# First context attention: keys and values three batches ahead, and the second turning and queries beside the first batch

**Trace summary.** How to read it: one execution, slowest core, us unless ns; L and a number is a source line. 1 busy time by engine, 2 the same in 40 slices (tenths; PEclk the granted TensorE clock), 3 DMA queues, 4 the chain that set the end, 5 groups by cost and what they waited for, 6 DMA issues and landing times. The chain is left out here.

```text
span 901.3 us, 19146 instructions
## 1 busy us (share of the span) xinstructions
PE 763.8 (85%) x7000; PEld 510.4 (57%) x7000; DVE 569.3 (63%) x1295; ACT 428.8 (48%) x1281; POOL 314.9 (35%) x379
## 2 busy tenths in 40 slices
PE   5999999698799999967777299999388886777996
PEld 4788888445333333345456288888267774365334
DVE  3565555539699999976796533222578776455474
ACT  3656666462565664234365100000367883655572
POOL 2111120027577888721350440100554432233002
PEclk9899999897799999998897599999679997989899
DMA  8011530000020000000001046542456310000001
GB/s 260 18 43 53 191 108 1 2 1 1 24 71 0 1 1 1 0 1 1 1 2 48 24 132 195 181 135 76 140 164 218 105 42 1 1 3 3 0 1 49
DMA packets 44893, 51.79 MB, mean 57 GB/s; under 512 B 7072, under 2 KB 40832, under 8 KB 44544
## 3 DMA queue, kind: packets, MB, share of 16 engines
q1 hardware_dynamic: 40256, 43.48, 15.5%
q0 software_dynamic: 1536, 4.20, 1.6%
q10 hardware_dynamic: 3008, 2.88, 0.9%
HBM read 45.31 MB, written 5.24 MB: 56 GB/s over the span
## 5 line engine op out<-in xcount | busy, mean ns | idle before, releaser
L968 PE MATMUL r_u_ps<-r_t_in,l_same_head 128*128 128x512 f32 x124 | 69.5, 643 | 1.4 <-DVE r_t_in L892 0.2
L1362 ACT ACTIVATE a_prob<-a_s_ps,a_negmax 128x256 f32<-128x256 f32 x128 | 59.1, 485 | 19.5 <-DVE a_negmax L1418 19.5
L936 POOL TENSOR_TENSOR r_q_in<-r_state,rec_q 128x512 f32<-128x512 f32 x62 | 68.0, 1097 | 0.0
L1737 ACT ACTIVATE a_prob<-a_s_ps,a_negmax 128x256 f32<-128x256 f32 x128 | 58.6, 482 | 19.4 <-DVE a_negmax L1773 18.4
L2334 PE MATMUL m_h_ps<-m_rowsT,l_w 128*128 128x256 f32 x256 | 58.7, 390 | 0.0
L1424 DVE COPY a_probT<-a_w_ps 128x512 f32<-128x512 f32 x48 | 31.5, 688 | 38.9 <-PE a_w_ps L1283 38.9
L1773 DVE TENSOR_REDUCE a_negmax<-a_s_ps 128x2 f32<-128x512 f32 x64 | 41.2, 684 | 22.6 <-PE a_s_ps L1653 19.7
L2334 PEld LDWEIGHTS m_h_ps<-m_rowsT,l_w 128*128 128x128 f32 x256 | 50.3, 197 | 7.2
L2345 PE MATMUL m_y_ps<-l_w,m_hidden 128*128 128x256 f32 x240 | 53.9, 379 | 0.0
L2380 ACT ACTIVATE m_rowsT<-m_xt_ps,l_B_s,l_B_g 128x256 f32<-128x256 f32 x16 | 8.2, 560 | 93.3 <-PE m_xt_ps L2322 86.7
L2248 DVE TENSOR_SCALAR m_hidden<-m_h_ps,l_b 128x256 f32<-128x256 f32 x64 | 28.0, 480 | 37.9 <-PE m_h_ps L2334 37.9
(11 more groups left out here) (388 smaller groups left out, 1881.5 us busy)
## 6 DMA issues: line engine op xcount, KB each, us to landing
l_w<-in_B_w SPq DMA_DIRECT2D x16, 1024.0 KB, 5.8
a_ctxT<-in_ctxT SPq DMA_DIRECT2D x31, 256.0 KB, 2.8
a_ctx<-in_ctx SPq DMA_DIRECT2D x16, 256.0 KB, 2.8
expert_out<-m_y ACTq DMA_DIRECT2D x7, 256.0 KB, 5.7
all_X<-in_x SPq DMA_DIRECT2D x4, 256.0 KB, 5.2
l_b<-in_B_b SPq DMA_DIRECT2D x1, 1024.0 KB, 5.3
all_xnT<-own_rows SPq DMA_DIRECT2D x1, 1024.0 KB, 6.5
routed_rows<-ffn_xn SPq DMA_DIRECT2D x8, 128.0 KB, 1.8
```

The lines of the kernel that those rows point to most:

```text
L936: ins = nc.gpsimd.tensor_tensor(q_in[i % 2][m][:, :, :, :], twice(state[i % 2][m]), steps("q", 2 * i - 1, 2, m), ALU.mult)
L968: nc.tensor.matmul(u_ps[m][:, :, :, :], same_head[:, :], t_in[m][:, :, :, :], start=False, stop=True).then_inc(u_mm[m], 1)
L1362: ins = nc.scalar.activation(prob[n % 2][:, r, m, :], s_ps[r][:, m, :], ACT.Exp, bias=negmax[n % 2][:, r, m:m + 1], accum_out=den[n % 2][: ...
L1737: ins = nc.scalar.activation(prob[n % 2][:, r, m, :], s_ps[r][:, m, :], ACT.Exp, bias=negmax[n % 2][:, r, m:m + 1], accum_out=den[n % 2][: ...
```

**Old kernel.**

| | before |
|---|---|
| time, median of 3 runs | 900.33 us (899.58 to 900.87) |
| the profiled execution's own time | 903.07 us |
| its span in the profile | 901.3 us |
| mean granted TensorE clock | 0.922 of full |
| TensorE matmul busy | 763.8 us, 85% |
| VectorE busy | 569.3 us, 63% |
| ScalarE busy | 428.8 us, 48% |
| GpSimd busy | 314.9 us, 35% |

**Reference program.**

```python
def _L0_xattn_ref(values, keys, queries, Wv, Wk, Wq, Wo, bo):
    v = (values @ Wv.T).reshape(N, -1, H, D)
    k = (keys @ Wk.T).reshape(N, -1, H, D)
    q = (queries @ Wq.T).reshape(N, -1, H, D)
    energy = jnp.einsum('nqhd,nkhd->nhqk', q, k)
    attn = jax.nn.softmax(energy / jnp.sqrt(jnp.float32(E)), axis=3)
    out = jnp.einsum('nhql,nlhd->nqhd', attn, v).reshape(N, -1, H * D)
    return out @ Wo.T + bo
```

**Patch.** There are three buffers of keys and values in place of two (`AHEAD = 3`), and keys and values of batch n + 3 are computed in the turn of batch n. Keys of batch 2 come before the first scores, values of batch 2 and the turning of chunk 1 after them, and the queries of chunk 1 between the second and third transposes of batch 0. ScalarE's reads of them stand between its exponentials of batch 0. Chunks 2 and 3 stay at batches 5 and 9.

```diff
+    AHEAD = 3
+    TURNED_BESIDE = {4 * c - 3: c for c in range(2, NT // 2)}
...
-        keysT = [sc.sb(f"keysT{j}", [P, KD, S]) for j in range(2)]
+        keysT = [sc.sb(f"keysT{j}", [P, KD, S]) for j in range(AHEAD)]
-        vals = [sc.sb(f"vals{j}", [P, 2, 2, 8, 32]) for j in range(2)]
+        vals = [sc.sb(f"vals{j}", [P, 2, 2, 8, 32]) for j in range(AHEAD)]
...
-        uses += projections(0) + turning(0) + projections(1) + querying(0)
+        uses += projections(0) + turning(0) + projections(1) + querying(0) + projections(2) + turning(1)
...
+                if r == 1 and n == 0:
+                    uses += querying(1)
...
-            uses += projections(n + 2)
+            uses += projections(n + AHEAD)
...
# TensorE
                 query(0)
+                keys_of(2)
                 scores(0)
+                values_of(2)
+                turn(1)
                 for n in range(B):
-                    ahead = n // 4 + 1 if n % 4 == 1 and n // 4 + 1 < CH else None
+                    ahead = TURNED_BESIDE.get(n)
                     for r in range(4):
                         transposes(n, r)
                         if r == 1 and n % 2 == 0 and n > 0:
                             output(n // 2 - 1)
+                        if r == 1 and n == 0:
+                            query(1)
                         if r == 1 and ahead is not None:
                             turn(ahead)
                     if n + 1 < B:
                         scores(n + 1)
                     if ahead is not None:
                         query(ahead)
-                    if n + 2 < B:
-                        keys_of(n + 2)
+                    if n + AHEAD < B:
+                        keys_of(n + AHEAD)
                     values(n)
-                    if n + 2 < B:
-                        values_of(n + 2)
+                    if n + AHEAD < B:
+                        values_of(n + AHEAD)
...
# ScalarE
                 take_query(0)
-                for r in range(4):
-                    exps(0, r)
+                take_keys(2)
+                exps(0, 0)
+                take_values(2)
+                exps(0, 1)
+                take_turned(1)
+                exps(0, 2)
+                exps(0, 3)
+                take_query(1)
...
-                    if n + 2 < B:
-                        take_keys(n + 2)
+                    if n + AHEAD < B:
+                        take_keys(n + AHEAD)
...
-                    if n + 2 < B:
-                        take_values(n + 2)
+                    if n + AHEAD < B:
+                        take_values(n + AHEAD)
```

More of the change, by code:

```diff
@@ L1138, in querying, with transposing @@
             return [(("q", c), (query_taken, ONE + c + 1))]
-        uses += projections(0) + turning(0) + projections(1) + querying(0)
+        def transposing(n, r):
+            return [((n, r), transposed(n, r))]
+        uses += projections(0) + turning(0) + projections(1) + querying(0) + projections(2) + turning(1)
         for n in range(B):
             for r in range(4):
-                uses.append(((n, r), transposed(n, r)))
+                uses += transposing(n, r)
                 if r == 1 and n % 2 == 0 and n > 0:
                     uses.append((("out", n // 2 - 1), (x_added, ONE + n // 2)))
[L1146 to L1149, removed]
-            uses += projections(n + 2)
+                if r == 1 and n == 0:
+                    uses += querying(1)
+                if r == 1 and n in TURNED_BESIDE:
+                    uses += turning(TURNED_BESIDE[n])
+            if n in TURNED_BESIDE:
+                uses += querying(TURNED_BESIDE[n])
+            uses += projections(n + AHEAD)
         uses.append((("out", NT - 1), (x_added, ONE + NT)))
@@ L1203, in spread_out @@
                                             half[:, :].unsqueeze(1).to_broadcast([P, 4 * KD, 2 * HD]), ALU.mult).then_inc(spread_ready, 1)
-                for j in range(2):
+                for j in range(AHEAD):
                     nc.gpsimd.memset(vals[j][:, :, :, :, :], 0.0).then_inc(zeroed, 1)
@@ L1269, in scores @@
                         pe.wait_ge(exp_done, ONE + 4 * n)
-                    keys = keysT[n % len(keysT)]
+                    keys = keysT[n % AHEAD]
                     for m in range(KD):
@@ L1296, in values @@
                                 for r in range(4):
-                                    nc.tensor.matmul(o_ps[32 * r:32 * r + 32, 0, 2 * m + j, :], vals[n % 2][:, e, c, 4 * m + r, :],
+                                    nc.tensor.matmul(o_ps[32 * r:32 * r + 32, 0, 2 * m + j, :], vals[n % AHEAD][:, e, c, 4 * m + r, :],
                                                      probT[n % 2][:, r, m, c, e * T:(e + 1) * T], start=(e == c == 0), stop=(e == c == 1))
@@ L1342, in take_keys @@
                     act.wait_ge(k_mm, ONE + n + 1)
-                    if n >= 2:
-                        act.wait_ge(s_mm, ONE + 4 * (n - 1))
-                    nc.scalar.activation(keysT[n % 2][:, :, :], bank(("k", n))[:, :].rearrange("p (m s) -> p m s", m=KD), ACT.Copy).then_inc(k_ready, 1)
+                    if n >= AHEAD:
+                        act.wait_ge(s_mm, ONE + 4 * (n - AHEAD + 1))
+                    nc.scalar.activation(keysT[n % AHEAD][:, :, :], bank(("k", n))[:, :].rearrange("p (m s) -> p m s", m=KD), ACT.Copy).then_inc(k_ready, 1)
                 def take_values(n):
                     act.wait_ge(v_mm, ONE + n + 1)
-                    if n < 2:
-                        act.wait_ge(zeroed, ONE + 2)
+                    if n < AHEAD:
+                        act.wait_ge(zeroed, ONE + AHEAD)
                     else:
-                        act.wait_ge(pv_mm, ONE + n - 1)
+                        act.wait_ge(pv_mm, ONE + n - AHEAD + 1)
                     for e in range(2):
-                        nc.scalar.activation(vals[n % 2][:, e, :, :, e * HD:(e + 1) * HD].rearrange("p c i d -> p (c i) d"),
+                        nc.scalar.activation(vals[n % AHEAD][:, e, :, :, e * HD:(e + 1) * HD].rearrange("p c i d -> p (c i) d"),
                                              bank(("v", n))[:, :].rearrange("p (i e d) -> p i e d", e=2, d=HD)[:, :, e, :], ACT.Copy).then_inc(v_ready, 1)
```

**Estimate beforehand.** TensorE was taken to set the pace in the stage's steady state and to wait at its two ends; -6.2 + 1.8 - 0.4 + 1.3 = -3.5 us gave 896.9 us, range 894.8 to 899.8.

**After the run.** New time over old: 0.9956, so close to no change.

| | before | after |
|---|---|---|
| time, median of 12 runs each | 901.07 us | 897.08 us |
| ratio, 95% interval | | 0.9956 (0.9947 to 0.9964) |
| span of the profiled execution | 901.3 us | 895.6 us |
| its own time | 903.07 us | 897.43 us |
| mean granted TensorE clock | 0.922 | 0.92 |

What follows compares the result with a forecast made beforehand.

Steps and rivals of the forecast that it cites:

- The amount moved: Loop of this stage: three sets of 1.9 us plus 0.5 us of turning leave it, 6.2 us less.
- What comes back as waiting at the end: End of the stage: one more batch without projections takes 6.7 us, so 1.3 us turn into waiting.
- The clock: Start of the stage: with the gaps filled TensorE's granted clock stays full, saving 0.4 us on the second scores.
- ScalarE sets the pace of the transposes anyway: First batch: ScalarE paces the transposes, so the full clock was counted only for the second scores, 0.4 us.
- The delay of the second scores: First batch: added values, turning, queries and ScalarE copies put the second scores, at 27.59 us before, 1.8 us later.
- The way to slower that was named: Before the second scores: clock halves anyway, added work costs about 7 us, not 1.8; time near 902.5 us; slower 0.09.
- The stages behind only shift: Behind this stage: the later stages only move in time, with no term of their own in the sum.

**Why the time fell by 4 us, and how the prediction's steps fared.**

The main cause: about 6.2 us of TensorE's work (one batch's keys and values, one turning, one query set) was moved out of the loop of this stage to its start. In the loop TensorE has next to no idle time (busy 19.8 to 20.0 us of every 20 between 30 and 150 us); at the start it stood idle 2.71 us before the first scores and 1.89 us before the first transposes. Measured in the traces, 5.78 us came off between the second scores and the next stage; 1.21 us of that was paid back between first and second scores and 1.06 us before the first scores, so the next stage starts 3.51 us earlier (172.20 to 168.69 us). The whole kernel went from 901.07 to 897.08 us, 3.2 to 4.8 us less. That it is the moved work, in these gaps, was shown by runs: with keys and values alone the next stage started 2.00 us earlier, with turning and queries alone 1.59 us; and with everything moved but the keys put behind the first scores, so that the first gap stayed empty, only 0.28 us were left of the 3.51. What is shown is the gain of the stage; that the whole kernel fell by as much is a measurement of its own, and the last paragraph of this section says how loosely the two hang together.

The prediction was 896.9 us, from a gain of 3.5 us in this stage. That sum came out to 0.01 us in the trace, but not through all its terms. That the time came within 0.2 us too is in part luck: the base was 900.33 us, the median of three runs, where twelve have 901.07 (and 900.33 - 3.5 is 896.8), and the whole kernel gained 3.99 us. The terms:

- The amount moved, said to be 6.2 us: the trace of before has 3.70 us for keys and values (row starts 150.02 to 151.94 and 153.47 to 155.25), and the batches with turning and queries take 2.55 us less when these are gone (0.59 and 1.96). That step held.
- What comes back as waiting at the end, said to be 1.3 us: 0.9. The batch without projections took 6.43 us, as long as the last batch (6.42), where 6.7 had been allowed for the output product; that product fitted into the waits for the exponentials, 0.28 us each before.
- The clock, said to be worth 0.4 us from the second scores alone: 0.95 us. Before with throwaway products in both gaps and nothing moved, the stretch from first scores to next stage fell from 151.47 to 150.52 us. The step that failed is that ScalarE sets the pace of the transposes anyway: 0.51 us of it came off before the second scores, where the transposes had run at half clock.
- The delay of the second scores, said to be 1.8 us at full clock: 1.72 us, that is 8.07 less the 6.35 us that the same stretch took with the gaps filled by throwaway work. The prediction worked out only 0.5 us of it, as values and turning overfilling the second gap, and put the rest; the runs give 0.85 us to keys and values, by ScalarE's copy of the values between two exponentials, and 0.87 to turning and queries.
- A term that was missing, and the real miss: the third values buffer must be cleared, one more memset on GpSimd in the row that starts at 8.6 us, while VectorE scales the rows of x. That pair of scalings went from 1.42 to 2.25 us, ScalarE's last square root and all behind it came late. With that clearing moved behind the scalings, the first scores came at 20.89 instead of 21.79 us and the next stage at 167.78 instead of 168.69; the median was 895.6 us. The sum had put the clearing of the third buffer at nothing. One clearing is worth 0.87 to 0.89 us of the 1.06; the rest is that in the trace of before one scaling got in between two clearings and in the trace of after none did.

The late start of 1.06 us was hidden by the clock (0.55 us more than said) and the end (0.4 us less waiting); so the total was hit with a term left out.

The page on memory of the Trainium skill, "SBUF — State Buffer", section "Who interferes with whom", says that a `tensor_scalar` of VectorE in a two-port mode and a GpSimd instruction shut each other out of a shared pair of ports, and the one that comes second blocks fully. The traces agree as far as they go: beside the clearings the longest of the six scalings took 1.94 us in the kernel after and 1.12 us in the kernel before, where the median one took 0.41 us; and the second clearing of before, which a scaling had come ahead of, took 1.11 us instead of 0.95. Which mode the scalings ran in, no row shows.

The way to slower that was named, the clock falling all the same and the added work at twice its price, did not occur in the kernel after (granted clock 1.00 at 22 to 24 us). In a kernel in which the clock does fall, with the keys behind the first scores, the keys took 3.41 us and the second scores came at 33.09 instead of 29.86 us; from first to second scores that is 11.49 - 6.86 = 4.63 us more than before, where the prediction had put 7. That stage still started the next one 0.28 us ahead of before, not behind.

"The stages behind only shift" is not shown. The part behind the stage has the same instructions in all eight profiled kernels and took between 725.2 and 730.0 us in them (729.1 before, 726.9 after). Turning and queries alone brought the stage 1.59 us but the whole kernel 0.37 to 0.70%, 3.3 to 6.3 us. Of the 5.7 us between the spans of the profiled executions of before and after, 3.51 were there at the start of the next stage, only 0.83 were left at the first matmul of the recurrence behind it, and 4.9 came behind that. So some of a whole-kernel difference of this size is made behind the stage, and how far it hangs on the moment at which the next stage starts is open.

**What to carry to other kernels.**

Where TensorE is full in a loop and waits at its start, work of later batches moved into the start gaps is a gain, if it fits the gap: measure both gaps, place the pieces by length, take off what their copies cost the engine that paces the first batch (here 0.85 us for keys and values on ScalarE, though TensorE had room for them), and take off what the end of the loop turns into waiting (here the batch fell to the pace of the exponentials, 6.43 us, and gave 2.79 of 3.70 us). An added buffer is not only memory: look for everything that runs over the number of buffers, above all clearings on GpSimd at the start, and put them where VectorE is idle. A stage's gain below half a per cent should be read at the start of the next stage, since the rest of this kernel varied by 5 us.

**What the runs showed of the hardware.**

A clearing of GpSimd (0.95 us) held up VectorE's scalings, and one scaling could wait through two of them: in the kernel after, the first scaling took 1.94 us, where one alone takes 0.41. In other traces a scaling got in between: with keys and values alone, the three clearings cost two scalings 0.94 and 1.11 us. Either way the pair of scalings ended behind the last clearing, at 10.78 to 10.93 us with two and at 11.65 to 11.82 us with three.

The granted clock fell after the gap of 2.71 us in every kernel that left that gap empty. How soon it came back differed with what followed: with scores and turning nearly back to back (turning and queries alone) it was 0.89 on average in the window from 24 us, while before, with an idle stretch of 1.89 us behind the scores, it was 0.50 there and until after 28 us.

```profile
24.00:26.00 2.00, 2.00 (x10) 1.61 (x10) 1.25 (x3) 2.00 (x11) 0.00 (x0) 0.50 0.00 0
26.00:28.00 2.00, 2.00 (x12) 1.47 (x14) 1.36 (x3) 0.73 (x3) 0.34 (x1) 0.50 0.00 0
28.00:30.00 2.00, 2.00 (x20) 1.48 (x17) 0.81 (x2) 0.38 (x2) 0.28 (x1) 0.87 0.04 8
```

(These are the windows of before.) The Trainium skill, "TensorE: Matmul & The Clock Gate", section "What's actually happening", has half rate as the default state that activity lifts; the trace agrees in that every window of 20 us from 30 to 150 us, with TensorE busy for 19.8 us or more, shows 1.00.

In the next stage the clock took back part of the gain (0.50 from 225 to 235 us after, 0.66 and 0.83 in the halves of that stretch before). Its gate products, with the same instructions, in the trace of before and then of after:

```profile
229.06 4.11 PE L466 MATMUL p_acc<-l_R_up,rec_low 16*128 16x256 f32 x16
```

```profile
226.83 7.19 PE L466 MATMUL p_acc<-l_R_up,rec_low 16*128 16x256 f32 x16
```

They took 7.19 us in the six kernels whose next stage started at 171.92 us or earlier, and 4.1 us in the two where it started at 172.20 or later (4.11 and 4.08). By the first matmul of the recurrence only 0.8 of the 3.5 us were left (236.89 and 236.06 us). Whether the earlier start itself brings the half clock there is not shown. Behind that matmul the execution of after took 659.5 us and that of before 664.4; why is open.
